# Reordering the seams of a two-by-two block-product FFN: an earlier bank copy on ScalarE, two silu products one step later on VectorE, and another order of work where the layer begins

**Profile.** One profiled execution on the slowest core, in us unless ns is written; L12 is line 12 of the kernel. 1 busy time (PEld: TensorE's weight loads), 2 busy tenths in 40 slices (PEclk: granted clock), 3 DMA queues, 4 the chain that ended last, 5 costly groups with the idle time before them and its releaser, 6 DMA issues.

```text
span 2152.4 us, 36083 instructions; the slowest of 8 cores (2130.7 to 2152.4 us)
## 1 busy us (share of the span) xinstructions
PE 2027.5 (94%) x13088; PEld 1154.4 (54%) x13088; DVE 1294.9 (60%) x1730; ACT 886.5 (41%) x1294; POOL 110.9 (5%) x189
## 2 busy tenths in 40 slices
PE   2789999999999999998899999999999999999997
PEld 1556766666675757554444444444444444444443
DVE  3535555555554545665684875847748578486682
ACT  3645555555554555552441431513405235042230
POOL 1100000000000000122000000000000000000000
PEclk9999999999999999999899999999999999999998
DMA  7539303030303020523520110101102012011113
GB/s 200 178 51 171 78 17 60 2 60 2 60 1 60 1 40 2 232 82 138 200 74 15 60 60 28 63 28 59 60 15 74 30 45 74 13 62 44 45 40 137
DMA packets 26307, 143.11 MB, mean 66 GB/s; under 512 B 3856, under 2 KB 3984, under 8 KB 16528
## 3 DMA queue, kind: packets, MB, share of 16 engines
q0 software_dynamic: 10288, 59.78, 12.2%
q1 hardware_dynamic: 15120, 80.75, 10.7%
q10 hardware_dynamic: 720, 0.19, 0.0%
HBM read 159.57 MB, written 23.07 MB: 85 GB/s over the span
## 4 chain that ended last, share of the span: by engine, by line
PE 83%; DVE 8%; issue 5%; ACT 2%; DMA 1%; SPq 0%; DVEq 0%; POOL 0%; ACTq 0%; POOLq 0%
PE HALF L848 25%; PE HALF L914 18%; PE PJ L763 14%; PE PJ L746 10%; PE TP L684 3%; PE SC L781 3%; PE PJ L728 3%; PE OP L795 2%; DVE HBUF_l L1139 2%; ACT XTM_l L1272 1%; PE SC L728 1%; DVE KS_l L1006 1%; PE SC L763 1%; PE TP L672 1%; PE SC L746 1%
## 5 line engine op out<-in xcount | busy, mean ns | idle before, releaser
L914 PE MATMUL HALF<-DDG_l,HBUF_l 128*128 128x512 bf16 x1792 | 393.9, 383 | 0.0
L1294 ACT COPY PS_l<-TP 128x512 bf16<-128x512 bf16 (+3 forms) x400 | 217.2, 548 | 317.7 <-PE TP L684 311.7
L763 PE MATMUL PJ<-XHF_l,W_l 128*128 128x512 bf16 (+1 forms) x1424 | 333.3, 370 | 11.4 <-DVE KS_l L1006 5.7
L848 PE MATMUL HALF<-Z_l,S_l 128*128 128x448 bf16 x1536 | 319.9, 359 | 0.0
L914 PEld LDWEIGHTS HALF<-DDG_l,HBUF_l 128*128 128x128 bf16 x1792 | 176.8, 99 | 215.4 <-issue 18.8
L1239 DVE TENSOR_TENSOR YS_l<-YS_l,HALF 128x2048 f32<-128x2048 f32 (+1 forms) x57 | 128.2, 2250 | 255.2 <-PE HALF L914 255.2
L746 PE MATMUL PJ<-W_l,XHF_l 128*128 128x256 bf16 x1888 | 235.8, 275 | 6.7 <-DVE KS_l L1006 4.6
L848 PE MATMUL HALF<-YF_l,S_l 128*128 128x448 bf16 x1024 | 218.8, 357 | 20.5 <-DVE TG_l L1168 16.9
L848 PEld LDWEIGHTS HALF<-Z_l,S_l 128*128 128x128 bf16 x1536 | 152.6, 99 | 146.1 <-issue 2.0
L1039 DVE TENSOR_REDUCE STAT<-SC 128x1 f32<-128x1280 f32 (+6 forms) x112 | 211.8, 1891 | 11.5
L746 PEld LDWEIGHTS PJ<-W_l,XHF_l 128*128 128x128 bf16 x1888 | 178.5, 99 | 30.6 <-issue 10.9
(11 more groups left out here) (88 smaller groups left out, 2147.4 us busy)
## 6 DMA issues: line engine op xcount, KB each, us to landing
RGU_l<-u_blob SPq DMA_DIRECT2D x64, 512.0 KB, 3.4
W_l<-f_blob POOLq DMA_DIRECT2D x24, 1024.0 KB, 9.5
XT_l<-x_full SPq DMA_DIRECT2D x16, 1024.0 KB, 9.1
RDN_l<-u_blob POOLq DMA_DIRECT2D x64, 256.0 KB, 3.6
wo_bf<-f_blob POOLq DMA_DIRECT2D x1, 8192.0 KB, 59.4
WO_l<-wo_bf SPq DMA_DIRECT2D x4, 2048.0 KB, 8.3
YT_l<-x_full SPq DMA_DIRECT2D x7, 1024.0 KB, 4.9
y_res<-YT_l SPq DMA_DIRECT2D x7, 1024.0 KB, 4.0
```

The lines of the kernel that those rows point to most:

```text
L763: mm = e.matmul(bank[:, 0:width], w[:, c * 256 + a * 128: c * 256 + (a + 1) * 128], B.XHF[:, c * R.tk + lo: c * R.tk + lo + width], start= ...
L848: mm = e.matmul(bank_of(R, n, bank), w[:, c * 128:(c + 1) * 128], x[c], start=(c == 0 and not more), stop=(c == 7), skip_group_check=more)
L914: mm = e.matmul(half[:, d:d + 512], B.HBUF[:, c2 * R.tq + j * 128: c2 * R.tq + (j + 1) * 128], B.DDG[:, c2 * 2048 + d:c2 * 2048 + d + 512] ...
L1294: e.copy(B.PS[:, g0 * 128:(g0 + gn) * 128], TP[g % 2][:, 0:gn * 128]).then_inc(tp_cp, 1)
```

**Starting point.**

| what | before |
|---|---|
| time, median of 3 runs | 2147.56 us (2145.92 to 2147.77) |
| profiled execution: its own time, span of its slowest core | 2153.95 us, 2152.4 us |
| spans of cores 0, 2, 4, 6 (even) | 2134.4, 2130.7, 2147.4, 2151.8 us |
| spans of cores 1, 3, 5, 7 (odd) | 2145.5, 2152.0, 2152.0, 2152.4 us |
| mean granted TensorE clock, cores 0 to 3 and 4 to 7 (medians) | 0.991, 0.983 |
| TensorE busy, slowest core | 2027.5 us (94%) |
| VectorE, ScalarE busy, slowest core | 1294.9 us (60%), 886.5 us (41%) |

**Task.**

```python
def _L0_attn_ref(x, Wqkv, bqkv, Wo, bo):
    kqv = x @ Wqkv + bqkv
    ...
    scores = jnp.einsum('bsnh,btnh->bnst', k, q) / math.sqrt(HEAD_SIZE)
    scores = jnp.triu(scores) + -10000.0 * jnp.tril(ones, k=-1)
    attn = jax.nn.softmax(scores, axis=2)
    out = jnp.einsum('bnkq,bknh->bqnh', attn, v)
    out = out.reshape(b, s, NUM_HEADS * HEAD_SIZE)
    return out @ Wo + bo

def _L0_ffn_ref(hidden_state, gate_w, gate_scale, up_w, up_scale, down_w, down_scale):
    Wg = _dequant(gate_w, gate_scale)      # (w - 128) * scale
    Wu = _dequant(up_w, up_scale)
    Wd = _dequant(down_w, down_scale)
    g = jnp.einsum('bsh,ih->bsi', hidden_state, Wg)
    u = jnp.einsum('bsh,ih->bsi', hidden_state, Wu)
    h = jax.nn.silu(g) * u
    return jnp.einsum('bsi,hi->bsh', h, Wd)

x = x + _L0_attn_ref(_layernorm(x, axis=-1), ...)      # H 2048, 16 heads, x (4, 2048, 2048)
x = x + _L0_ffn_ref(_layernorm(x, axis=-1), ...)       # I 8192
```

**Modification.** In the units: before, ScalarE's copy for an even unit waited until all products of the pair before were done; now it waits for the second of the four silu products (on an even core also the one of the plain part). VectorE runs the other two products of an odd unit behind the first sum of the next even unit, and not at the end of the odd unit. The silus wait for all the products, as the copy did. Where the layer begins: the first two down chunks are dequantized in units 1 and 2, and not both in unit 2; on an even core the transposes of the last token tile stand behind the fourth product of unit 0, and its plain product ahead of the seventh, where both stood behind the unit, and ScalarE's copies of the tile and the plain silu come ahead of the centring for unit 1 and of the other silus; VectorE makes the token sums, the first weight sums, the last evacuation and the norm of the last tile in another order on each kind of core.

```diff
@@ -212,7 +212,7 @@
 
     def down_chunks(self, n):
 
-        return {0: (), 1: (), 2: (0, 1)}.get(n, (n - 1,))
+        return (n - 1,) if n else ()
 
     def z_cols(self, j):
 
@@ -888,6 +888,9 @@
                 e.wait_ge(z6_ok, len(R.z_tiles()))
                 e.wait_ge(pj_ev, len(R.unit))
             product(n, "d", B.S6, summed(B.Z6))
+            if R.plain and n == 0:
+                for i in range(4):
+                    y_group(R.nq - 1, i)
             e.wait_ge(sv_ok, 5 * n + 4)
             e.wait_ge(c_ok, 6 * n + 1)
             product(n, "b", B.S2, B11, more=True)
@@ -896,6 +899,10 @@
             if n == 0:
                 e.wait_ge(z7_ok, len(R.z_tiles()))
             product(n, "a", B.S7, summed(B.Z7), more=True)
+            if R.plain and n == 0:
+                e.wait_ge(tp_cp, R.group["y", R.nq - 1, 3])
+                e.wait_ge(c_ok, 3)
+                plain(0)
             if n == 0:
                 e.wait_ge(z3_ok, len(R.z_tiles()))
             product(n, "c", B.A11[n % 2], B12, more=True)
@@ -943,14 +950,6 @@
                 down_tile(*user[1:])
             else:
                 block_unit(user[1])
-            if user == ("u", 0):
-                if R.plain:
-                    for i in range(4):
-                        y_group(R.nq - 1, i)
-                    e.wait_ge(tp_cp, R.group["y", R.nq - 1, 3])
-                    e.wait_ge(c_ok, 3)
-                    plain(0)
-                e.wait_ge(tp_cp, R.group["y", R.nq - 1, 3])
 
     def vector_engine(e, R):
         B = BUFS[R]
@@ -1072,6 +1071,7 @@
                             token_block(0, 0, lo, hi), ALU.subtract
                             ).then_inc(z4_ok, 1)
             if not R.plain and j == R.nq - 1:
+                last_sum(*R.z_parts()[0])
                 last_sum(*R.z_parts()[1])
             e.tensor_tensor(z_block(B.Z6, lo, hi), token_block(0, 0, lo, hi),
                             token_block(0, 1, lo, hi), ALU.add
@@ -1117,6 +1117,8 @@
                 evac(u)
             if n is not None:
                 p_norm(n)
+            if s is R.slots[-1]:
+                break
             if summed is not None:
                 token_sums(summed)
             summed = s["yt"]
@@ -1125,12 +1127,26 @@
                 summed = None
             for u in s["units"][1:]:
                 evac(u)
-        y_norm(R.nq - 1)
-        last_sum(*R.z_parts()[0])
-        for k in range(5):
-            weight_sum(0, k)
-        if not R.plain:
-            token_sums(R.nq - 1)
+        assert summed is None
+        last = R.nq - 1
+        if R.plain:
+            token_sums(last - 1)
+            weight_sum(0, 0)
+            weight_sum(0, 1)
+            last_sum(*R.z_parts()[0])
+            evac(("o", last, 3, 0))
+            for k in range(2, 5):
+                weight_sum(0, k)
+            y_norm(last)
+        else:
+            evac(("o", last, 3, 0))
+            y_norm(last)
+            token_sums(last - 1)
+            weight_sum(0, 0)
+            weight_sum(0, 1)
+            token_sums(last)
+            for k in range(2, 5):
+                weight_sum(0, k)
 
         e.wait_ge(d_scale, 32)
 
@@ -1143,6 +1159,15 @@
         def hidden(n, row, lo, width):
             cc = (n - 1) % R.igr + row
             return B.HBUF[:, cc * R.tq + lo:cc * R.tq + lo + width]
+
+        def last_products(n):
+
+
+            e.wait_ge(c_ok, 6 * n + 6)
+            product_of(n, hidden(n, 0, R.sn, R.sn), bank_of(R, n, "c"), 0,
+                       B.TG[2][:, :])
+            product_of(n, hidden(n, 1, R.sn, R.sn), t_bufs(B, n)[0][:, :], 1,
+                       B.TG[0][:, :])
 
         def combine(n):
 
@@ -1167,6 +1192,9 @@
             e.wait_ge(m_mm, m + 2)
             e.tensor_tensor(t1[:, :], t1[:, :], bank_of(R, n, "c"),
                             ALU.subtract).then_inc(c_ok, 1)
+            if not up and n:
+                last_products(n - 1)
+                e.wait_ge(h_ok, R.per_pair * q)
             e.wait_ge(m_mm, m + 3)
             e.wait_ge(c_ok, 6 * n + 1)
             e.tensor_tensor(t0[:, :], t1[:, :], bank_of(R, n, "a"), ALU.add
@@ -1208,11 +1236,8 @@
                 e.wait_ge(c_ok, 6 * n + 5)
                 product_of(n, hidden(n, 0, 0, sn), t1[:, :], 0,
                            B.TG[1][:, :])
-                product_of(n, hidden(n, 0, sn, sn), bank_of(R, n, "c"), 0,
-                           B.TG[2][:, :])
-                e.wait_ge(c_ok, 6 * n + 6)
-                product_of(n, hidden(n, 1, sn, sn), t0[:, :], 1,
-                           B.TG[0][:, :])
+            if n == NU - 1:
+                last_products(n)
 
         def down_weights(ic):
             e.wait_ge(d_dn, 16 * (ic + 1))
@@ -1356,18 +1381,22 @@
             q, up = n // 2, n % 2
             t0, t1 = t_bufs(B, n)
             if not up:
-                if q:
-                    e.wait_ge(h_ok, R.per_pair * q)
                 if R.plain and n:
+                    e.wait_ge(h_ok, R.per_pair * (q - 1) + 1)
                     plain_silu(n)
-            if up and q:
-                e.wait_ge(h_ok, R.per_pair * q)
+            if q:
+                e.wait_ge(h_ok, R.per_pair * (q - 1) + R.plain + 2)
             e.wait_ge(m_mm, 7 * n + 1)
             e.copy(t1[:, :], bank_of(R, n, "b")).then_inc(sc_ok, 1)
-            if n + 1 < NU and not (R.plain and n == 0):
+            if R.plain and n == 0:
+                last_copies()
+                plain_silu(0)
+            if n + 1 < NU:
                 centre(n + 1)
             if up:
                 continue
+            if q:
+                e.wait_ge(h_ok, R.per_pair * q)
             e.wait_ge(c_ok, 6 * n + 4)
             silu(n, B.TG[3][:, :], bank_of(R, n, "b"), 1).then_inc(sg_ok, 1)
             e.wait_ge(c_ok, 6 * n + 5)
@@ -1375,11 +1404,6 @@
             e.wait_ge(c_ok, 6 * n + 6)
             silu(n, B.TG[2][:, :], bank_of(R, n, "c"), 0).then_inc(sg_ok, 1)
             silu(n, B.TG[0][:, :], t0[:, :], 1).then_inc(sg_ok, 1)
-            if R.plain and n == 0:
-                last_copies()
-                plain_silu(0)
-                centre(1)
-
     def by_kind(program):
 
         def both(e):
```

**Forecast.** TensorE was taken to set the end on both kinds of core. Even cores save 10 us, odd cores 11 us; the smaller counts: 2147.6 - 10 = 2137.5 us, range 2131 to 2145 us.

**Outcome.** Run time stayed within half a per cent, down by 0.34%.

The change makes the kernel faster by a third of a per cent: 2142.3 us against 2150.4 us for the kernel before in the same comparison (medians of 10 runs each), ratio 0.9966 with a 95% interval of 0.9955 to 0.9977, which is 7.3 us.

What follows compares the result with a forecast made beforehand.

Steps and rivals of the forecast that it cites:

- The smaller of two savings counts: Whole kernel: cores of both kinds end within 0.6 us, so the time falls by the smaller saving, 10 us.
- The even cores' own term: Even cores, beginning: 12.2 us of TensorE waits go, about 2 us of new waits come: -10 us.
- The odd cores' steady units: Odd cores between down matmuls: VectorE's gaps remain, so about 1 us for each of seven stretches, 7 us.
- The odd cores' beginning: Odd cores, first units: 2.7 us from unit 2's double dequantization, and about 1 us at the beginning.
- The feared other side: Odd cores: delayed second sum costs 0.5 us in each of 31 pairs, clock falls: 2152 us; slower, chance 0.05.
- the rest of the beginning: Odd cores, beginning, apart from the wait in unit 2: about 1 us saved.

**Why the forecast came true, and which of its terms were wrong.**

**The outcome and its cause.** The kernel went from 2150.4 to 2142.3 us, 0.34% by the ratio, because the odd cores, which set the end, became 9.2 us shorter (median span 2145.3 to 2136.1 us). The main cause is the one line that spreads the first two down chunks over units 1 and 2: with both in unit 2, VectorE stood idle for 4.29 us until the second chunk was loaded, TensorE waited 2.96 us for a weight sum behind it, and TensorE's clock fell. Alone the line made the odd cores 4.8 us shorter and the kernel 0.32% faster (ratio 0.9968, interval 0.9948 to 0.9989), and with this line alone undone their first nine units took 106.3 to 107.4 us again, against 101.5 us. The new order between units (ScalarE's earlier copy and the two silu products behind the next unit's first sum), alone, made the odd cores 2.1 us shorter and the kernel's time no different (ratio 0.9991, interval 0.9977 to 1.0005).

The traces of core 1 add the parts up: 6.0 us in the first nine units (107.5 to 101.5 us; the spread alone gives 5.8 us), 1.9 us in the seven later stretches of units together (the order between units alone gives 2.0 us), and 1.2 us at two waits ahead of the first block product (5.7 to 4.9 us for the normed tile, 3.2 to 2.8 us for the token sum), together 9.1 us. These two waits kept their old length in the runs with the spread alone and with the order between units alone, and had the new one with only the spread undone, so they go with the new order of sums and norm; no run had that order by itself.

**"The smaller of two savings counts" was the right rule on a wrong reading.** The forecast took both kinds of core to end together, because in the profiled execution four of them did, within 0.6 us. In 19 executions of the kernel before, an odd core was the slowest each time, and the medians are 11 us apart (2145.3 and 2134.3 us). In the profiled execution even cores 4 and 6 stood late because their mean granted clock was 0.984 and 0.983 there, against 0.992 on core 0. So the even cores, from which the forecast took its 10 us, had no say. One execution with unequal clocks can't tell which kind of core sets the end.

**The even cores' own term came out right by two errors.** The forecast was 12.2 us of waits gone and 2 us of new ones; the median span fell by 11.0 us. From the first block product to the first down matmul core 0 went from 95.4 to 80.0 us (core 2 from 93.2 to 80.7 us), so the beginning gave 15.4 us there, more than forecast. The new order between units then gave 4 us back, which the forecast did not see: 14 of the 16 stretches of down matmuls on core 0 took 31.34 us instead of 31.08, and one took 31.69 us. It was seen again with that order alone (31.34 us), whose even cores ended 5.4 us later. The second tile of a stretch may begin only when all silus of the even unit ahead of it are done. Before, the last silu ended 3.11 us after the down matmuls began and the second tile started at 3.45 us, right behind the first; after the change that silu ends at 3.57 us and the tile starts at 3.72 us. With one of the two moved products put still later they are at 3.77 and 3.92 us, the stretch takes 31.54 us, and the trace names the silu as what TensorE waits for, 15 times 0.3 us. That last silu reads a buffer and not the PSUM half that the tile writes; the one ahead of it, which reads the half, ends at 2.96 us, before the first tile is through. So the tile waits for more than it needs; no run tried the shorter wait.

**The odd cores' steady units: the mechanism right, the size too large.** The forecast said that VectorE would still fall behind, since its two gaps behind ScalarE's copies, 1.88 and 0.85 us, would remain, and gave each of seven stretches about 1 us. The gaps remained to the hundredth, and a stretch went from 88.77 to 88.53 us, a quarter of that; all seven together gave 1.9 us and not 7. In the settled pairs nothing was gained at all: the same product of two following odd units lies 22.47 us apart before and 22.61 us after, and the little that a stretch gains lies in its first turns. VectorE's work (19.5 us in a pair) and its gaps (2.94 us before, 3.07 after) fill the whole pair: they form a loop, and moving two products from one place in it to another doesn't shorten it. It even grew by 0.13 us, because the second sum now waits 0.24 us for the product ahead of it, where it waited 0.10 us for the first sum. That VectorE's load sets the loop was shown by leaving out half of its dequantization on the odd cores: the pair fell to 21.18 us, TensorE's own time, all the waits in these stretches were gone, and these cores ended near 2111 us.

**The odd cores' beginning: too small, since the clock was left out.** The forecast gave 2.7 us for the wait in unit 2. The spread alone shortened the first nine units by 5.8 us (core 1: 107.5 to 101.7 us). Of these 2.96 us are the wait itself and 0.66 us a wait in unit 3 that is gone with it; both are listed some 0.16 us too short, as the last section explains. Another 1.7 us is the clock. Behind the wait 8 matmuls took 2.77 us from start to start (1066.31 to 1069.08 us) against 1.51 us with the chunks spread, and the next 16 took 3.61 us against 3.19 us. The granted clock was 0.81 and 0.76 there (averages over windows that hold both levels, 1.2 and 2.4 GHz), and stayed at 1.00 with the chunks spread. TensorE had just stood idle for 2.96 us. The Trainium skill ("TensorE: Matmul & The Clock Gate", Part 1) says that the array falls to half rate when idle and comes back after activity; the trace agrees, with 8 matmuls in 2.98 us instead of 1.68 us behind the wait. The shorter waits of the later stretches (1.2 us at most before the change) left the granted clock at 1.00.

**The feared other side.** The forecast's strongest way to no gain was a wait of 0.5 us for the second sum in each of 31 pairs, with a lower clock on the busier engine. The wait came: 0.38 us at most, 23 times, 8.7 us in all. In the loop it cost next to nothing: with one of the moved products put behind the second sum the wait vanished, 8.6 us came back at the first sum of the odd units (9.5 to 18.1 us), and the pair took 22.60 us as before that edit. In the first turns of a stretch it did cost: with that edit a stretch took 87.98 us instead of 88.53, and three odd cores took 3.3 to 3.6 us less from the first block product to the end, in the one execution that there is. So the change as it stands is some 3.5 us short of what this order gives the odd cores. The clock did not fall: the odd cores' means were 0.989 to 0.992, and core 1 went from 0.990 to 0.992.

**The sum, and the luck in it.** The forecast of 10 us stands against 8.1 us of medians, 7.3 us by the ratio. It is near in good part by luck: it was taken from the even cores, which did not set the end. Rightly taken from the odd cores, its terms were 7 us for the steady units, 2.7 us for the wait in unit 2 and 1 us for the rest of the beginning, near 11 us. On core 1 they measured 1.9 us, 5.8 us and 1.2 us: the first was over three times too large and the second less than half of what it should have been, and the two errors partly cancel.

**What to carry to other kernels.**

When an engine's work and its round trips to another form a loop that is longer than TensorE's work, moving work within the loop only moves the wait, apart from the first turns: shorten the work or a round trip, and judge by the length of a stretch, not by the sum of named waits. Look first for a place where two pieces of work that share one load buffer follow each other in an in-order engine, since everything behind them waits for the second load, and after a wait as long as the one here (3 us) TensorE pays a second time with its clock. Before a saving is given to one kind of core, take the spans of several executions to see which kind sets the end.

**What the runs showed of the hardware that was not expected.**

- Named waits and time are different sums. In the stretches after the first nine units core 1's listed waits fell from 22.8 to 15.9 us, while seven stretches became 1.9 us shorter. A wait is listed too short: a matmul's record is 0.35 us long, but the next matmul can start 0.19 us after its start, so some 0.16 us of each wait is hidden in the record ahead of it, and a wait that is split in two loses it twice. A very short one is not listed at all: in the kernel after, 16 matmuls that took 3.03 us from start to start at one place took 3.32 us at another (1336.71 to 1340.03 us), with no wait shown.
- VectorE's wait on its own result is not free here: the second sum stood 0.24 us behind the last silu product that it waited for (row below, kernel after, core 1), 0.92 us from start to start, while an operation behind such a product without a wait starts 0.59 us after it. The Trainium skill ("VectorE: DVE Perf Modes", "The DRAIN you can't avoid") reports that for eight chained copies a semaphore after each cost nothing extra; for the operations of this row it did, and the row decides.

```profile
1352.03 0.62 DVE L1200 TENSOR_TENSOR TG_l<-TG_l,HALF 128x448 f32<-128x448 f32 x1 [0.24 <-DVE HBUF_l L1155]
```
